# Gated cross attention with routed experts, one core: the second layer normalisation's subtract-and-scale done by GpSimd (Pool) instead of VectorE (DVE)

## What was changed

Pool subtracts the mean and multiplies by the root right after making the root, in the same two-scalar operation that DVE had. The semaphore that told DVE of the root goes; Pool waits for its own step in its place. DVE waits for `xn2` of the tile before ahead of overwriting `mv2`. DVE's other operations keep their order.

```diff
@@ -215,7 +215,7 @@
         pv_ready, rT_ready, rT_done, attn_done = (sem(n) for n in ("pv_ready", "rdenT_ready", "rdenT_done", "attn_done"))
         attn_hi_done, attn_lo_done = sem("attn_hi_done"), sem("attn_lo_done")
         o_ready = sem("o_ready")
-        var2_ready, rstd2_ready, xn2_ready = sem("var2_ready"), sem("rstd2_ready"), sem("xn2_ready")
+        var2_ready, xn2_ready = sem("var2_ready"), sem("xn2_ready")
         x2T_ready, x2T_hi_done, x2T_lo_done = sem("x2T_ready"), sem("x2T_hi_done"), sem("x2T_lo_done")
         za_ready, zb_ready, top_done, e_exp_done, zg_done = sem("za_ready"), sem("zb_ready"), sem("top_done"), sem("e_exp_done"), sem("zg_done")
         zgT_ready, zgT_hi_done, zgT_lo_done = sem("zgT_ready"), sem("zgT_hi_done"), sem("zgT_lo_done")
@@ -307,6 +307,14 @@
                     signal(pool.tensor_tensor(lo[:, c, 0:D], w_raw[:, c, :], hi[:, c, 0:D].bitcast(f32),
                                               ALU.subtract), w_split, DC * n + c + 1)
 
+            def normalise2(t):
+                pool.wait_ge(var2_ready, t + 1)
+                then(inv_sqrt(rstd2[:], veps2[:], mv2[:, 1:2]))
+                if t:
+                    pool.wait_ge(x2T_ready, t)
+                pool.tensor_scalar(xn2, x[:, t, :], mv2[:, 0:1], rstd2[:], ALU.subtract, ALU.mult) \
+                    .then_inc(xn2_ready, 1)
+
             def keys(b):
 
 
@@ -370,8 +378,7 @@
                     values(b + 1)
                 if s % TB == 0 and b + 2 < B:
                     rstd_batch(b + 2)
-                pool.wait_ge(var2_ready, s + 1)
-                signal(inv_sqrt(rstd2[:], veps2[:], mv2[:, 1:2]), rstd2_ready, s + 1)
+                normalise2(s)
                 if s == 0:
                     split_weight(bw_hi, bw_lo, bw_in_s, 2)
 
@@ -757,14 +764,9 @@
             def stats_of_residual(t):
                 dve.wait_ge(dve_step, x2_step[0])
                 then(dve.bn_stats(stats2[:], x[:, t, :]))
+                if t:
+                    dve.wait_ge(xn2_ready, t)
                 dve.bn_aggr(mv2[:], stats2[:]).then_inc(var2_ready, 1)
-
-            def normalise2(t):
-                dve.wait_ge(rstd2_ready, t + 1)
-                if t:
-                    dve.wait_ge(x2T_ready, t)
-                dve.tensor_scalar(xn2, x[:, t, :], mv2[:, 0:1], rstd2[:], ALU.subtract, ALU.mult) \
-                    .then_inc(xn2_ready, 1)
 
             def tokens2_T(t):
                 dve.wait_ge(x2T_hi_done, t + 1)
@@ -878,11 +880,7 @@
                     take_off(s + 2, 0)
                     if s:
                         stats_of_residual(s)
-                    else:
-                        normalise2(s)
                     row_max(s + 2, 1)
-                    if s:
-                        normalise2(s)
                     take_off(s + 2, 1)
                     if s == 0:
                         tokens2_T(s)
@@ -940,13 +937,11 @@
             residual(t)
             stats_of_residual(t)
             attention(t + 1)
-            normalise2(t)
             attention_lo(t + 1)
             tokens2_T(t)
             residual(t + 1)
             stats_of_residual(t + 1)
             result(t - 1)
-            normalise2(t + 1)
             router(t)
             for h in range(2):
                 last_half("x2T", x2T_hi, x2T_lo, h, h + 1)
```

## What the kernel has to compute

```python
def _layernorm(x, axis=-1, eps=1e-05):
    m = jnp.mean(x, axis=axis, keepdims=True)
    v = jnp.var(x, axis=axis, keepdims=True)
    return (x - m) / jnp.sqrt(v + eps)
...
# x: (4, 256, 512); ctx_4096: (4, 64, 512); 32 heads of 16 in 8 key/value groups
def _L0_xattn_ref(q, k, v, w_q, w_k, w_v, w_out, mask):
    ...
    scores = jnp.einsum('bghnd,bgsd->bghns', query, key) / D_HEAD ** 0.5
    scores = jnp.where(mask, scores, jnp.finfo(scores.dtype).min)
    attention = jax.nn.softmax(scores, axis=-1)
    out = jnp.einsum('bghns,bgsd->bghnd', attention, value)
    ...
    return out @ w_out.T
# 64 experts of rank 8, the 16 best of the router weighted by a softmax
def _L0_ffn_ref(x, A_w, B_w, Wq_w, keys):
    q = jnp.einsum('bsd,rd->bsr', x, Wq_w)
    scores = jnp.einsum('bsr,er->bse', q, keys)
    top_vals, top_idx = jax.lax.top_k(scores, TOP_K)
    ...
    z = jnp.einsum('bsd,nd->bsn', x, A_w)
    ...
    out = jnp.einsum('bsn,on->bso', z_gated, B_w) * SCALING
    return out
x = x + jnp.tanh(g_xattn[0]) * _L0_xattn_ref(_layernorm(x, axis=-1), ctx_4096, ctx_4096, ...)
x = x + jnp.tanh(g_ffn[0]) * _L0_ffn_ref(_layernorm(x, axis=-1), ...)
return x
```

## Baseline

| | |
|---|---|
| time, median of 3 runs | 196.84 us (196.42 to 197.59) |
| the profiled execution's time | 196.43 us |
| its span in the profile | 194.7 us |
| mean granted TensorE clock | 0.972 |
| PE busy | 172.8 us (89%) |
| DVE busy | 157.1 us (81%) |
| ScalarE (ACT) busy | 100.3 us (51%) |
| Pool busy | 68.5 us (35%) |
| chain that ended last | PE 54%, DVE 29%, ACT 5%, POOL 4%, issue 4%, DMA 3% |

### Its profile

One profiled execution on the slowest core, in us unless ns is written; L12 is line 12 of the kernel. 1 busy time (PEld: TensorE's weight loads), 2 busy tenths in 40 slices (PEclk: granted clock), 3 DMA queues, 4 the chain that ended last, 5 costly groups with the idle time before them and its releaser, 6 DMA issues.

```text
span 194.7 us, 3646 instructions
## 1 busy us (share of the span) xinstructions
PE 172.8 (89%) x1372; PEld 151.9 (78%) x1372; DVE 157.1 (81%) x342; ACT 100.3 (51%) x181; POOL 68.5 (35%) x124
## 2 busy tenths in 40 slices
PE   5761999987978999999699999998999989999893
PEld 5751997886957988999579889997797878769771
DVE  0369747997698999999987999979879998847951
ACT  2091686757827653766366527853563376420310
POOL 7371787098889711840210117600101100011000
PEclk9996699999997999999999999999999999999999
DMA  5977013104010000100001001000010010001002
GB/s 179 351 295 271 0 43 119 57 32 127 11 42 12 0 3 0 54 3 0 0 0 57 2 0 57 0 0 3 0 56 3 0 56 0 3 0 54 3 0 108
DMA packets 4785, 9.74 MB, mean 50 GB/s; under 512 B 912, under 2 KB 912, under 8 KB 4640
## 3 DMA queue, kind: packets, MB, share of 16 engines
q1 hardware_dynamic: 4176, 8.43, 11.8%
q10 hardware_dynamic: 592, 1.08, 1.7%
HBM read 7.41 MB, written 2.10 MB: 49 GB/s over the span
## 4 chain that ended last, share of the span: by engine, by line
PE 54%; DVE 29%; ACT 5%; POOL 4%; issue 4%; DMA 3%; POOLq 0%; DVEq 0%; ACTq 0%
PE ps_m L228 9%; PE ps_m L229 8%; PE ps_m L230 8%; PE ps_t L1029 5%; PE ps_t L970 4%; DVE q_both L632 4%; PE ps_m L1044 3%; DVE probs L683 3%; DMA x<-in_x 3%; DVE smax L673 3%; PE ps_s L228 3%; ACT q_both L389 2%; PE ps_t L228 2%; PE ps_s L230 2%; PE ps_s L229 2%
## 5 line engine op out<-in xcount | busy, mean ns | idle before, releaser
L427 ACT ACTIVATE probs<-probs 128x512 f32<-128x512 f32 x32 | 20.3, 633 | 27.9 <-DVE probs L683 27.7
L291 POOL TENSOR_SCALAR veps<-mv 128x1 f32<-128x1 f32 (+1 forms) x12 | 2.7, 227 | 68.9 <-DVE mv L760 55.4
L683 DVE TENSOR_TENSOR probs<-ps_s,smax 128x512 f32<-128x512 f32 x32 | 22.0, 686 | 0.7
L673 DVE TENSOR_REDUCE smax<-ps_s 128x8 f32<-128x512 f32 x32 | 21.7, 677 | 0.8 <-PE ps_s L1012 0.8
L1011 PE MATMUL ps_s<-kb_hi,q_both 128*128 128x256 f32 x64 | 18.2, 313 | 4.1 <-DVE probs L683 3.8
L693 DVE TENSOR_REDUCE den<-probs 128x8 f32<-128x512 f32 x32 | 20.5, 678 | 0.9 <-ACT wk L440 0.8
L228 PE MATMUL ps_m<-aw_hi,x2T_hi 128*128 128x288 f32 x56 | 17.8, 318 | 0.8 <-DVE x2T_lo L632 0.8
L1011 PEld LDWEIGHTS ps_s<-kb_hi,q_both 128*128 128x128 f32 x64 | 12.1, 188 | 6.9 <-DVE probs L683 4.4
L229 PE MATMUL ps_m<-aw_lo,x2T_hi 128*128 128x288 f32 x56 | 17.0, 303 | 0.0
L230 PE MATMUL ps_m<-aw_hi,x2T_lo 128*128 128x288 f32 x56 | 16.9, 302 | 0.0
L1012 PE MATMUL ps_s<-kb_lo,q_mask 128*128 128x256 f32 x64 | 16.2, 281 | 0.0
(11 more groups left out here) (174 smaller groups left out, 523.1 us busy)
## 6 DMA issues: line engine op xcount, KB each, us to landing
x<-in_x SPq DMA_DIRECT2D x4, 512.0 KB, 10.6
out_x<-x SPq DMA_DIRECT2D x8, 256.0 KB, 2.0
wq<-in_wqT SPq DMA_DIRECT2D x2, 512.0 KB, 7.7
w_raw<-in_woT SPq DMA_DIRECT2D x1, 1024.0 KB, 11.2
w_raw<-in_aT SPq DMA_DIRECT2D x4, 256.0 KB, 3.1
w_raw<-in_bT SPq DMA_DIRECT2D x4, 256.0 KB, 3.1
ctxT<-in_ctxT ACTq DMA_DIRECT2D x1, 512.0 KB, 4.9
wk<-in_wkT ACTq DMA_DIRECT2D x1, 256.0 KB, 7.4
```

What stands on the lines that cost most here:

```text
L427: act.activation(view, view, ACT.Exp).then_inc(exp_done, 1)
L673: dve.reduce_max(smax[:, j, :], score_bank[j][:].rearrange("p (h s) -> p h s", s=CT), AX.X) \
L683: dve.tensor_tensor(bank_probs(t, j).rearrange("p g (h s) -> p g h s", s=CT), score_bank[j][:].rearrange("p (g h s) -> p g h s", g=2, s=CT ...
```

## Measured

Run time went up by 6.4%.

The changed kernel takes 209.78 us (median of 4 runs, 208.90 to 210.23) against 197.03 us before (median of 4); the ratio is 1.064, with a 95% interval of 1.060 to 1.069. It is 6.4% slower, where 196.1 us was forecast.

What follows compares the result with a forecast made beforehand. The prediction took PE and DVE to limit the kernel in turns where the change acts. Its terms, -0.2 - 0.45 + 0.25 - 0.35 = -0.75 us, gave about 196.1 us, with a range of 195.1 to 197.4 us.

Steps and rivals of the forecast that it cites:

- strongest way to the other side: Pool's pass takes 1.2 us, relay 0.7 us longer at tiles 2, 4, 6, 7; kernel about 198.2 us; slower had chance 0.15.
- full reliefs: DVE's relief: router at tile 7 0.8 us sooner (net minus 0.35), tile 5 minus 0.45, tile 0 about 0.2 us sooner.
- tiles 1 and 3: Tiles 1 and 3: DVE is relieved, but PE is the chain, so zero.
- forecast price: Pool's moved 128x512 pass, estimated at 0.75 us, making the relay from root to normalised tile 0.25 us longer.
- forecast gain of 0.75 us: Whole kernel: the sum of the terms by tile, minus 0.75 us.
- Tiles 2 and 6: Tile 2: later relay offset by earlier DVE and ScalarE work, zero; tile 6: relay bare ahead of PE, plus 0.25 us.
- Tile 0: Tile 0: DVE's operation took 0.95 us beside a Pool operation, so Pool's is about 0.2 us sooner.
- Tiles 1, 3 and 4: Zero at each: PE is the chain at 1 and 3; at 4 earlier DVE and ScalarE work offsets the relay.
- tiles 5 and 7: Tile 5: operation leaves DVE's chain, minus 0.45 us; tile 7: normalised tile 0.25 later, router 0.8 sooner, minus 0.35 us.

## Looking back

### Why the prediction was wrong

**The price of the moved pass: this is the step that failed, and it is the main cause.** The prediction put Pool's subtract-and-multiply of 128x512 at 0.75 us. It takes 2.08 us, against 0.54 us on DVE. So the step from the root to the normalised tile grew from 0.59 us to 2.19 us and not to 0.83. The longer pass stands where PE waits for it, at all eight tiles: 12.5 us of such waits against 1.5 us before, 11.0 us more, while the kernel lost 12.75 us (209.78 against 197.03 us). That the price is the cause is shown by changing it alone. With mult and add on the same two per-partition operands (other numbers, all else the same) the pass took 765 ns and the kernel 197.76 us (10 runs), 12.0 us less. With the subtraction alone turned into an addition the pass took 763 ns and the kernel 196.66 us (one run), against 196.73 us for the kernel before beside both.

**How the price was misjudged.** It was taken from Pool's scalings of as large a tile, 0.62 us with constants and 0.73 us with a factor per partition. Those rows are all mult followed by add. Subtract was read as if it were an add. On Pool it isn't: subtract and mult takes 1935 ns with constants and 2083 ns with per-partition operands, mult and add 620 and 765 ns. The subtraction costs 1.32 us of a pass, the per-partition operands 0.15 us, whichever the pair. The only Pool row with a subtraction was the split of the weights, a subtraction of two tensors at 1.28 us. The prediction took it as the measure of its strongest way to the other side, a pass of 1.2 us and 198.2 us for the kernel. The direction was right and the size far too small, and the two reasons given for it, per-partition operands or a busy DVE, were not what made the pass long. Its own terms do not give 198.2 us either: 0.7 us more at four tiles is 2.8 us on 196.84, and even the full reliefs of 0.60, 0.45 and 0.2 us at tiles 7, 5 and 0 leave 198.4 us.

The Trainium skill, "GPSIMD Engine Reference", section "3.1 Elementwise — side-by-side cycle accounting", gives 769 ns as measured for 512 elements in a tight loop. This case's mult-and-add pass is near it with two per-partition operands, at 765 ns, and below it with constants, at 620 ns. The Trainium skill, "GPSIMD Engine Reference", section "4.1 Engine selection", in its row on elementwise add, mul and max, calls one-input operations on this engine roughly line-rate. Here mult and add took 765 ns against 544 ns on DVE, 1.4 times as long; subtract and mult took 2083 ns, 3.8 times as long, so that row cannot be carried over to a subtraction.

**Which tiles pay.** The prediction counted nothing at tiles 1 and 3, as PE was the chain there. That held while the pass was short: before, tile 1 was normalised 0.47 us ahead of its transposes (it ended at 77.67 us, and in the chain of waits they start at 78.14 us), and PE was busy in all of its stretch and that of tile 3 (19.93 of 19.93 us and 18.99 of 18.99). A pass that is 1.6 us longer uses up such a slack: in the kernel after, PE waits 1.3 us for the normalised tile in each of these two stretches, and they grew by 1.5 us each like the others.

**The relief of DVE, tile by tile.** Even at the forecast price the forecast gain of 0.75 us does not appear: with mult and add in the pass (765 ns) the kernel took 197.76 us against 196.73 us, 0.4% slower, and part of that lies ahead of where the change acts. From one residual addition to the next, that kernel's stretches of tiles 0 to 7 differ from those before by -0.28, +0.15, +0.04, +0.13, +0.15, -0.09, +0.20 and +0.02 us, in one execution of each. Forecast were -0.2, 0, 0, 0, 0, -0.45, +0.25 and -0.35 us. In sum that is +0.32 us and not -0.75. Tiles 2 and 6 came out about right. Tile 0 did in the number, and in part by luck: its low part started only 0.13 us earlier, and the granted clock of that stretch was 1.00 where it had been 0.91 before. Tiles 1, 3 and 4 took 0.13 to 0.15 us more where nothing was forecast. The two terms that carried the gain, tiles 5 and 7, did not. At both, DVE is ready for the low part sooner and then waits, since the high part, copied by ScalarE from the later transposes, is now last. The timeline of DVE in that kernel, at tile 5 and at tile 7:

```profile
156.87 0.67 DVE L700 TENSOR_REDUCE den<-probs 128x8 f32<-128x512 f32 x1
157.73 0.69 DVE L639 TENSOR_TENSOR x2T_lo<-ps_t,x2T_hi 128x512 fp32r<-128x512 f32 x1 [0.18 <-ACT x2T_hi L396]
...
180.40 0.21 DVE L725 MATCH_REPLACE8 logits<-top,part 128x64 f32<-128x64 f32 x1
181.45 0.42 DVE L639 TENSOR_TENSOR x2T_lo<-ps_t,x2T_hi 128x256 fp32r<-128x256 f32 x1 [0.84 <-ACT x2T_hi L396]
```

At tile 7 the router started and ended 0.9 us earlier, counted from the residual addition (forecast was 0.8), and DVE then sat idle for 0.84 us. The low part starts 4.59 us after the residual addition, exactly as before (181.45 - 176.86 and 180.68 - 176.09). At tile 5 the operation ahead of it (`den`, the softmax sums) starts 0.34 us earlier than before, but the low part itself only 0.07 us (5.01 us after the residual addition, and before 5.08). The prediction took 0.35 and 0.45 us off a chain on DVE without asking what would be last in its place. It was the other branch of the same relay, which the change had just made longer.

**What was ruled out.** Pool's extra load as such: with DVE normalising as before and Pool doing eight passes of subtract and mult behind it, 16.9 us of them, the kernel took 196.60 us (10 runs) against 196.73. Where the same passes stood ahead of the root's signal, it took 219.35 us (one run). Contention with DVE as the reason for 2083 ns: the pass took 2079 to 2092 ns at all eight tiles, whatever ran beside it. Contention does occur at tile 6, at a few tenths of a microsecond: with the pass as x * root + shift, Pool took 1.23 us there, beside a DVE subtraction, and 0.76 us elsewhere.

**The one tile that lost more.** In the changed kernel the stretch of tile 4 grew by 3.1 us instead of about 1.5, and in it the granted clock was down to 0.71 to 0.79 for 7 us, right behind 1.90 us in which PE waited for Pool. Two other kernels say that the extra 1.6 us are the clock's. With constants in the pass (1935 ns, so nearly as long) the clock stayed at 1.00 in that stretch, which grew by 1.32 us, and fell in the one of tile 7 (mean 0.90), which grew by 2.28 us where the changed kernel's grew by 1.28. With the extra pass ahead of the root's signal, three stretches at 1.00 grew by 2.05 to 2.20 us and five at 0.84 to 0.93 by 2.88 to 3.58.

**What is not settled.** That the longer wait brought the fall of the clock is argued, not shown: with constants in the pass PE waited 1.75 us for Pool ahead of the same transposes of tile 4, and the clock did not fall. No run varied the clock by itself. Why Pool's subtraction is slow, and whether it is as slow in the second place of a pair, was not measured.

### What to carry to other kernels

Price an operation that moves to Pool by rows with the same arithmetic, and not only with the same shape: here one subtract in place of an add made the pass 1.32 us longer, so x * root + shift beat (x - mean) * root on Pool even with the shift made in the waiting path (200.36 against 209.78 us), though the kernel in which DVE normalises stayed ahead of both. A relay of engines (statistics, root, normalised tile, transposes) that others wait for has to be summed as latency: a busy share of 35% says nothing on whether Pool may stand in it, as eight more Pool passes of 2.1 us cost nothing behind the signal that DVE waits for and over 20 us ahead of it. Before a relief is counted, look at the other input of the next operation; if that comes from the path which the change lengthens, the relief turns into a wait.

### What the runs showed of the hardware

- Pool's two-scalar operation over 128x512 f32: 620 ns for mult and add with constants, 765 ns with two per-partition operands; 763 ns for add and mult; 1935 and 2083 ns for subtract and mult. Between dependent operations with a semaphore Pool took 0.07 to 0.11 us.
- DVE's subtraction of the attention's low part, with both inputs in SBUF, took 1.07 us beside Pool's pass at tile 6, where its mean before was 0.685 us:

```profile
182.01 1.07 DVE L639 TENSOR_TENSOR attn_lo<-wq,attn_hi 128x512 fp32r<-128x512 f32 x1 [0.69 <-ACT attn_hi L460]
```

The Trainium skill, "SBUF — State Buffer", section "Who interferes with whom", states that a DVE instruction with two SBUF inputs contends with a GpSimd instruction that reads SBUF; this row agrees. The eight such subtractions took 5.9 us in all against 5.5 before, so it is a side effect and not the cause. In this row Pool's pass had started 0.23 us earlier, and DVE was slowed. With the pass as x * root + shift, DVE's subtraction started 0.10 us before Pool's pass at tile 6: it kept its 0.69 us, and Pool took 1.23 us instead of 0.76.
- A granted clock of 0.71 to 0.79 for 7 us, right after PE had been idle for 1.90 us and busy for 3.65 of 5.9 us, where the kernel before kept 1.00 in the same stretch; the kernel before had a mean granted clock of 0.59 from 60 to 64 us, in the stretch of tile 0, after PE had been busy for 2.38 of 4.55 us. PE's 128x512 matmuls, which start every 0.23 us at the full clock, started every 0.42 us there.
